# Weights and images laid out by the host, and coefficients that land in the mixing operand itself

### Which function is being tuned?

```python
def _sht(x):
    xf = jnp.fft.rfft(x, axis=-1) * (np.sqrt(TWO_PI) / NLON)
    return jnp.einsum('lmj,bcjm->bclm', P_ANA, xf)
def _isht(c):
    g = jnp.einsum('lmj,bclm->bcjm', P_SYN, c) * (1.0 / np.sqrt(TWO_PI))
    return jnp.fft.irfft(g, n=NLON, axis=-1) * NLON
...
# _ln_c(v): v less its mean, over its deviation, along the last axis
x_ft = _sht(_ln_c(x))
top = einsum('bixy,ioxy->boxy', x_ft[:, :, :32, :32], w1)   # complex
bot = einsum('bixy,ioxy->boxy', x_ft[:, :, -32:, :32], w2)  # complex
x = x + _isht(top and bot in degrees 0..31 and 32..63)
# then, not touched: a nibble shift by opcode, spiking attention with
# eight heads, and a mixture of eight experts (top 2 of 8) per token
```

### Which lines change?

The host hands in x as rows with their payload columns (the token number and a zero) already in place, so one transfer per batch has 4352 contiguous bytes per partition where it had rows of 512 bytes. The four weight arrays become one, laid out by chunk and partition with 16 KB contiguous in each. The coefficients in DRAM change from quarter-major to channel-major, and are loaded straight into the block operand, 8 KB per partition; VectorE and ScalarE only make the rotated rows, and the zero rows are set once in each of three buffers. SyncE now issues the coefficient loads, ScalarE still the stores. The mixing matmuls swap their operands: weights stationary, coefficients moving. So mixed orders have another order of rows and columns, which the loads of gin and the synthesis' evacuation follow.

```diff
-LW = 8
-WS = 2
+WS = 4
+SB = 3
...
-    coef = nc.dram_tensor("coefficients", [M // MQ, H, L, MQ * RB], F32, kind="Internal").ap()
+    coef = nc.dram_tensor("coefficients", [H, L, M // MQ, MQ * RB], F32, kind="Internal").ap()
...
-        wc = sb("wc", [P, WS, O, LW, M], at=both)
+        wc = sb("wc", [P, WS, LQ, M // 4, P], at=both)
...
+        def load_w(eng, n):
+
+            eng.dma_start(wc[:, n % WS].rearrange("p l m k -> p (l m k)"), t["mixing_weights"][n]).then_inc(s_w[n % WS], 16)
...
-                        sp.dma_start(x_sb[:, b * HP:(b + 1) * HP, 0:C], x_view[b]).then_inc(s_x[b % 2], 16)
+                        sp.dma_start(x_sb[:, b * HP:(b + 1) * HP, :], t["token_rows"][b]).then_inc(s_x[b % 2], 16)
...
-                            act.dma_start(coef[2 * m2 // MQ].rearrange("(ih ip) l f -> (ip l) ih f", ip=2),
-                                          quarter(n).rearrange("p ih m f -> p ih (m f)")).then_inc(s_cw[k], 16)
+                            act.dma_start(coef.rearrange("(ih ip) l q f -> (ip l) q ih f", ip=2)[:, n],
+                                          quarter(n).rearrange("p ih m f -> p ih (m f)")).then_inc(s_cw[n % 2], 16)
...
-                    for n in range(WS * LW // LQ, NCH):
-                        sp.wait_ge(s_mm, n - WS * LW // LQ + 1)
-                        load_late(sp, n)
+                    def load_coef(n):
+                        for half in range(2):
+                            sp.dma_start(sblk[64 * half:64 * half + H, n % SB, half].rearrange("i l m f -> i (l m f)"),
+                                         coef[:, half * L2 + n * LQ:half * L2 + (n + 1) * LQ].rearrange("i l q f -> i (l q f)"))\
+                                .then_inc(s_cc[n % SB], 16)
+
+                    for n in range(SB):
+                        load_coef(n)
+                    for n in range(NCH):
+                        if n + SB < NCH:
+                            sp.wait_ge(s_mm, n + 1)
+                            load_coef(n + SB)
+                        if n + WS < NCH:
+                            load_w(sp, n + WS)
...
-                        for l in range(LQ):
-                            dst = sblk[64:128, k, l, :, RB:2 * RB].rearrange("p (q m) f -> p q m f", q=M // MQ)
-                            src = coefc[64:96, k, :, l]
-                            nc.scalar.activation(dst[0:32], src, ACT.Copy)
-                            nc.scalar.activation(dst[32:64, :, :, 0:B], src[:, :, :, B:RB], ACT.Copy, scale=-1.0)
-                            ins = nc.scalar.activation(dst[32:64, :, :, B:RB], src[:, :, :, 0:B], ACT.Copy)
-                            if l % 2:
-                                ins.then_inc(s_sa, 1)
+                    def rotated(n):
+                        act.wait_ge(s_cc[n % SB], n // SB * 32 + 32)
+                        for l in range(0, LQ, 2):
+                            src, dst = sblk[64:96, n % SB, 1, l:l + 2], sblk[96:128, n % SB, 1, l:l + 2]
+                            nc.scalar.activation(dst[:, :, :, 0:B], src[:, :, :, B:RB], ACT.Copy, scale=-1.0)
+                            nc.scalar.activation(dst[:, :, :, B:RB], src[:, :, :, 0:B], ACT.Copy).then_inc(s_sa, 1)
...
-                            ins = nc.tensor.matmul(ps_m[:, half, t, :], sblk[:, n % 2, l, m:m + 4].rearrange("p m f -> p (m f)"),
-                                                   wc[:, c % WS, :, n * LQ % LW + l, m:m + 4], start=True, stop=True)
+                            ins = nc.tensor.matmul(ps_m[:, half, t, :], wc[:, n % WS, l, m, :],
+                                                   sblk[:, n % SB, :, l, 4 * m:4 * m + 4].rearrange("p h m f -> p h (m f)"),
+                                                   start=True, stop=True)
```

VectorE's part of the operand is cut in the same way. In the synthesis only access patterns differ:

```diff
-            return copy(orders[:, 2 * at:2 * at + 2, :, :, j],
-                        ps_g[:, n2 % 2].rearrange("p m (r bh) -> p m r bh", r=2))
+            return copy(orders[:, 2 * at:2 * at + 2, :, :, :, j],
+                        ps_g[:, n2 % 2].rearrange("p m (h r b) -> p m r b h", h=HP, r=2))
...
-                            src = mixed[op].rearrange("l (j h r) f -> j h l (r f)", j=4, h=2)[j, half]
+                            src = mixed[half].rearrange("l (j op o) f -> j op l (o f)", j=4, op=2)[j, op]
```

More of the change, by code:

```diff
@@ L92, in spectral_tables @@
         "pair_number": np.tile(np.arange(PAIRS), (P, 1)).astype(np.float32),
-        "token_row": (np.arange(NTILES)[None, :] * P + np.arange(P)[:, None]).astype(np.int32),
         "token_before": np.triu(np.ones((P, P)), 1).astype(np.float32),
@@ L119, in build @@
         minus_half = sb("minus_half", [P, 2 * HP])
-        x_view = t["x"].rearrange("b (hp ip) w c -> b (ip w) hp c", ip=2)
         slots = nc.dram_tensor("slots", [SLOT_TILES * P, XW], F32, kind="Internal").ap()
@@ L126, in build @@
         s_par = sem("norm_parameters_loaded")
-        mixed = spectral_conv(nc, t, sb, pb, sem, x_sb, ident, minus_half, x_view, routing, par_rows, s_par)
+        mixed = spectral_conv(nc, t, sb, pb, sem, x_sb, ident, minus_half, routing, par_rows, s_par)
         routing.allocate(sb)
@@ L202, in inverse_deviation, with spectral_conv @@
     return nc.gpsimd.tensor_tensor(tmp[:, 3, :], tmp[:, 2, :], minus_half[:, 0:tmp.shape[2]], ALU.pow)
-def spectral_conv(nc, t, sb, pb, sem, x_sb, ident, minus_half, x_view, routing, par_rows, s_par):
-    spectral_w = [t["L0_conv_w1r"], t["L0_conv_w1i"], t["L0_conv_w2r"], t["L0_conv_w2i"]]
-    coef = nc.dram_tensor("coefficients", [M // MQ, H, L, MQ * RB], F32, kind="Internal").ap()
+def spectral_conv(nc, t, sb, pb, sem, x_sb, ident, minus_half, routing, par_rows, s_par):
+    coef = nc.dram_tensor("coefficients", [H, L, M // MQ, MQ * RB], F32, kind="Internal").ap()
     mixed = nc.dram_tensor("mixed", [2, L2, P, M // 4 * 16], F32, kind="Internal").ap()
     with ExitStack() as both:
-        wc = sb("wc", [P, WS, O, LW, M], at=both)
+        wc = sb("wc", [P, WS, LQ, M // 4, P], at=both)
         s_w = [sem(f"mix_weights_{k}") for k in range(WS)]
[L217 to L232, removed]
+        def load_w(eng, n):
+            eng.dma_start(wc[:, n % WS].rearrange("p l m k -> p (l m k)"), t["mixing_weights"][n]).then_inc(s_w[n % WS], 16)
         with ExitStack() as a:
@@ L241, in spectral_conv @@
             tmp = sb("tmp", [P, 2, 4, HP], at=a)
-            token = sb("token", [P, NTILES], I32, at=a)
             ps_t = pb("ps_t", [P, 2, G * P], at=a)
@@ L249, in spectral_conv @@
             s_pana = sem("a_legendre_loaded")
-            s_token = sem("a_token_rows_loaded")
             s_x = [sem("x_loaded_0"), sem("x_loaded_1")]
@@ L262, in spectral_conv, with quarter @@
             s_cw = [sem("coefficients_stored_0"), sem("coefficients_stored_1")]
+            def quarter(q):
+                if q < 2:
+                    return c1[:, q]
+                done = f_sb[:, (q - 2) * MQ:(q - 1) * MQ].rearrange("p m q r b -> p (m q r b)")
+                return done.rearrange("p (ih m f) -> p ih m f", ih=HP, m=MQ)
             with nc.Block() as block:
@@ L268, in _ @@
                     sp.dma_start(efwd[:, :], t["fourier_forward"]).then_inc(s_const, 16)
-                    sp.dma_start(token[:, :], t["token_row"]).then_inc(s_token, 16)
                     for b in range(B):
@@ L321, in _ @@
                             inverse_deviation(nc, tmp[:, k], minus_half).then_inc(s_rstd, 1)
-                    pool.wait_ge(s_token, 16)
                     nc.gpsimd.memset(routing.zero[:, :], 0.0).then_inc(routing.s_zero, 1)
@@ L325, in _ @@
                     nc.gpsimd.memset(routing.zero[:, ROW:ROW + 1].bitcast(I32), TOKENS).then_inc(routing.s_zero, 1)
-                    nc.gpsimd.memset(x_sb[:, :, ROW + 1], 0.0)
-                    nc.gpsimd.tensor_copy(x_sb[:, :, ROW].bitcast(I32), token[:, :])
                 @block.tensor
@@ L385, in _ @@
                                     .then_inc(s_yT, 1)
[L387 to L391, removed]
                     for m2 in range(M // 2):
                         n = 2 * m2 // MQ
-                        k = n % 2
                         act.wait_ge(s_leg, m2 + 1)
@@ L402, in _ @@
                             act.wait_ge(s_c1, m2 + 1)
-                            act.dma_start(coef[2 * m2 // MQ].rearrange("(ih ip) l f -> (ip l) ih f", ip=2),
-                                          quarter(n).rearrange("p ih m f -> p ih (m f)")).then_inc(s_cw[k], 16)
+                            act.dma_start(coef.rearrange("(ih ip) l q f -> (ip l) q ih f", ip=2)[:, n],
+                                          quarter(n).rearrange("p ih m f -> p ih (m f)")).then_inc(s_cw[n % 2], 16)
         with ExitStack() as a:
-            coefc = sb("coefc", [P, 2, M // MQ, LQ, MQ, RB], at=a)
-            sblk = sb("sblk", [P, 2, LQ, M, 2 * RB], at=a)
-            mo = sb("mo", [P, 2, 2, LQ * M // 4, 16], at=a)
+            sblk = sb("sblk", [P, SB, 2, LQ, M, RB], at=a)
+            mo = sb("mo", [P, 2, 2, LQ * M // 4, RB], at=a)
```

(73 more changed lines are left out.)

### Where does the old version spend its time?

The page is one execution under the profiler, slowest core; times in us unless marked ns, Lnnn a source line. Parts: engine busy times, 40 slices in busy tenths (PEclk is TensorE's granted clock), DMA queues, the critical chain, the costliest instruction groups (busy, mean ns, idle before and its releaser), DMA issues. The chain is left out here.

```text
span 1289.1 us, 23769 instructions
## 1 busy us (share of the span) xinstructions
PE 991.3 (77%) x6627; PEld 835.3 (65%) x6628; DVE 857.2 (66%) x2738; ACT 653.0 (51%) x1398; POOL 562.6 (44%) x730
## 2 busy tenths in 40 slices
PE   9948756876677676868676353099999999999997
PEld 7838744654455564656565243088888888888886
DVE  7707633666579898897984756066666666666665
ACT  3427732454858877686755332044444444444443
POOL 3410000121122565755664668535555555555553
PEclk9968977977878878777787555599999999999999
DMA  9997966940010010000000001101111111111110
GB/s 263 229 249 154 240 164 156 269 118 20 20 50 20 20 45 23 29 15 23 21 16 27 20 24 35 61 23 44 42 48 48 50 41 48 46 50 48 49 34 7
DMA packets 111892, 93.12 MB, mean 72 GB/s; under 512 B 7980, under 2 KB 100524, under 8 KB 111049
## 3 DMA queue, kind: packets, MB, share of 16 engines
q1 hardware_dynamic: 83753, 62.28, 20.5%
q0 software_dynamic: 9056, 17.33, 4.1%
q10 hardware_dynamic: 19008, 12.59, 3.7%
HBM read 55.61 MB, written 38.32 MB: 73 GB/s over the span
## 5 line engine op out<-in xcount | busy, mean ns | idle before, releaser
L1734 POOL DMA_INDIRECT out_dram<-res,index x155 | 155.1, 1000 | 215.9 <-DVE res L1800 188.1
L1843 ACT ACTIVATE sil<-ps_h 128x512 f32<-128x512 f32 x155 | 92.5, 597 | 253.1 <-PE ps_h L1895 253.1
L1765 DVE TENSOR_TENSOR act_rows<-ps_h,sil 128x512 f32<-128x512 f32 x155 | 107.2, 692 | 131.9 <-ACT sil L1843 131.9
L1914 PE MATMUL ps_y<-r_raw,aT 128*128 x1240 | 163.8, 275 | 0.0
L161 POOL DMA_INDIRECT slots<-x_sb,r_pos x128 | 131.1, 1025 | 51.2 <-issue 36.0
L1914 PEld LDWEIGHTS ps_y<-r_raw,aT 128*128 128x128 f32 x1240 | 150.7, 192 | 0.1
L1893 PE MATMUL ps_h<-r_raw,uTh 128*128 x310 | 136.5, 440 | 1.9 <-DVE uTl L1759 1.6
L1894 PE MATMUL ps_h<-r_raw,uTh 128*128 x310 | 123.6, 399 | 0.0
L1895 PE MATMUL ps_h<-r_raw,uTl 128*128 x310 | 121.9, 393 | 0.0
L1093 PE MATMUL ps_q<-wqkv,zT 128*128 128x256 f32 x256 | 114.8, 541 | 0.0
L1205 POOL TENSOR_TENSOR x_sb<-x_sb,sy 128x256 f32<-128x256 f32 x64 | 43.7, 683 | 137.0 <-ACT sy L1351 136.8
(11 more groups left out here) (242 smaller groups left out, 2459.5 us busy)
## 6 DMA issues: line engine op xcount, KB each, us to landing
slots<-zero SPq DMA_DIRECT2D x4, 2652.0 KB, 23.6
pay<-slots SPq DMA_DIRECT2D x39, 272.0 KB, 2.8
coefc<-coefficients ACTq DMA_DIRECT2D x16, 256.0 KB, 6.3
mixed<-mo ACTq DMA_DIRECT2D x16, 256.0 KB, 8.8
gin<-mixed SPq DMA_DIRECT2D x16, 256.0 KB, 14.9
r_raw<-in_L_ffn_W SPq DMA_DIRECT2D x8, 508.0 KB
out_dram<-res,index POOLq DMA_INDIRECT x155, 2.2
pana<-in_legendre_analysis SPq DMA_DIRECT2D x1, 2048.0 KB, 12.3
```

What stands on the lines that cost most here:

```text
L1734: nc.gpsimd.indirect_dma_start(out_rows, bass.IndirectOffsetOnAxis(at, 0), res[:, m % RES, :], None, bounds_check=TOKENS - 1, oob_is_err=F ...
L1765: nc.vector.tensor_tensor(act_rows[:, k], ps_h[:, k, :, DFF:], sil[:, k], ALU.mult).then_inc(s_act, 1)
L1843: nc.scalar.activation(sil[:, k], ps_h[:, k, :, 0:DFF], ACT.Silu).then_inc(s_sil, 1)
L1914: ins = nc.tensor.matmul(dst, aT[:, k, (2 * e + h) * P:(2 * e + h + 1) * P], raw[:, 4 + h, col], start=(h == 0), stop=(h == 1))
```

### What were the times without the change?

| What | Value |
|---|---|
| median of 3 runs | 1293.12 us (1289.17 to 1298.66) |
| span of the profiled execution | 1289.1 us |
| analysis block | 0 to 93.3 us |
| mixing block | 93.3 to 187.7 us |
| PE busy, whole span | 991.3 us (77%) |
| mixing matmuls (L535), busy | 66.1 us |
| ScalarE building the operand (L498, L499, L500), busy | 20.0 + 13.2 + 12.7 us |
| VectorE building it (L454, L455, L456), busy | 13.3 + 9.1 + 8.8 us |
| evacuation of the mixing, VectorE (L466) and ScalarE (L510) | 22.0 and 18.8 us |
| granted TensorE clock, 60 to 78, 78 to 90, 100 to 110 us | 0.82, 0.64, 0.73 |

### What did the forecast say?

The front stages delay the expert stage that sets the end; TensorE was to limit mixing. Analysis 12, image load 1, first operand 1.5 and mixing 17 sum to 31.5 us off 1293: 1262 us, range 1250 to 1278.

### What happened to the run time?

Change in run time: -0.45%.

The changed kernel takes 1286.73 us as the median of 20 runs (1273.92 to 1290.90), the kernel before 1289.59 us (20 runs, 1287.75 to 1298.66). The ratio is 0.9955 with a 95% interval of 0.9934 to 0.9977: half a per cent faster, where 2.4% were forecast (from 1293 us, the median of three runs). The profiled execution has a span of 1278.2 us, against 1289.1 before; it is one of the five shortest of the changed kernel's 20.

What follows compares the result with a forecast made beforehand.

Steps and rivals of the forecast that it cites:

- Analysis block: Front of the kernel: without ScalarE's two stalls in issuing coefficient stores, the block ends near 81 us, 12 us less.
- The reason given for the faster weights: Weight loads ahead of mixing: 16 KB rows instead of 1 KB, so 8.4 MB need some 22 us, not over 40.
- Image load: Load of x at the front: long rows give about 1 us, as VectorE paces that stage.
- Building the first operand: Before the first mixing matmul: only the rotated half of the blocks is left to build, 1.5 us less.
- Mixing: Mixing block's matmuls: TensorE becomes the limit, 81 us fall to 64, its slower start included, 17 us less.
- TensorE's own part: Mixing matmuls: 3.81 us for half a chunk, 61 us for sixteen halves, 64 us with the slower start.
- ScalarE's shorter building: Mixing: ScalarE's building per chunk shrinks from 5.7 to 2.4 us, making ScalarE shorter than TensorE's 7.6 us.
- the DMA term: Mixing loads and stores: the same 16.8 MB, half of them at nearly twice the rate, take about 55 us.
- The strongest way to be slower: Mixing: 2 MB weight chunks hold up coefficients queued behind; mixing ends after 187 us, kernel about 1300 us; slower 0.03.

### Why was the prediction wrong?

**The outcome.** Forecast were 1262 us, 31.5 us less than before; measured were 1286.73 us against 1289.59, a ratio of 0.9955. In the profiled executions the front of the kernel gained about 14 us in the analysis block and lost half of it in the mixing block. The main cause is that stores of the mixed orders, in rows of 512 bytes from ScalarE's queue, starved beside the new loads of late weights in rows of 16 KB from SyncE's queue: a store issued at 98.87 us held its buffer to 127 us, and TensorE stood still for 19.73 us, and for 3.74 us two chunks on. With the late weights left out (the last four chunks mixed with the weights of the first four) the mixing block took 72.8 us instead of 101.0 and the kernel 1259.33 us; with the same bytes in rows of 2 KB, in eight transfers, 85.2 us and 1269.92 us.

**Analysis block, forecast 12 us less: the size was right.** The reasoning was that ScalarE would no longer stand 5.02 and 4.82 us in the issue of coefficient stores, as the weights would be in before. The block ended at 79.51 us instead of 93.26, 13.75 us less; the issues took 0.37 us, with the weights in by 51 us. But the stalls were only 9.1 us of it, and 1.2 us came from an earlier start. The other 3.6 us go with the Legendre matmuls themselves, for which the sum had no term: they were busy for 15.0 us instead of 19.2, at a granted clock of 1.00 (58.2 to 76 us) instead of 0.75 (59.4 to 90 us), where TensorE had stood for 4.56 and 3.84 us behind the stalls (from 68.7 and 79.4 us, a little after the 67 and 77 us of the prediction, when the issues began). So the size is in part luck. The prediction had the stalled issue behind a ring that weight loads fill; the trace before has the weights in SyncE's queue and the stores in ScalarE's, 762 and 602 packets from 70 to 74 us. That the stores drained slowly beside the weights fits the stall, but it was not tried alone.

The reason given for the faster weights, their long rows, was also wrong as a condition: with the early weights in rows of 1 KB, as before the change, but in transfers over all 128 partitions, they moved at 240 to 350 GB/s instead of 190, were in by 60 us, and no store was held up. What made the old loads slow is left among what else they had: transfers onto 32 partitions each, and four arrays read in strides. That late weights in transfers onto 16 partitions went at some 150 GB/s, with the same array and rows that onto 128 reached 430, points to the partitions; this was not tried alone for the early loads. Long rows did add speed: in rows of 16 KB the early weights moved at about 430 GB/s. The Trainium skill, "SBUF — State Buffer", section "Door 1: The DMA port swizzle", says that the rate depends on how many of the memory's ports a transfer's partitions reach, and gives 189 GB/s for partitions 0 to 31 at 1 MiB. The trace before agrees: its 1 MB transfers onto 32 partitions moved 0.76 MB in each of the stretches 41 to 45 and 45 to 49 us, 189 GB/s.

**Image load, forecast 1 us less.** The Legendre matmuls started 1.2 us earlier (58.19 after 59.38). But in the seven profiles with the new image load they started at 57.75 to 59.41 us, so a gain of 1 us is not shown. (The rows of the new image load have 8704 bytes, 16 tiles of 136 numbers, and not the 4352 told of with the change.)

**Building the first operand, forecast 1.5 us less: nothing came.** From the first coefficient load to the first mixing matmul it took 7.4 us before and 7.57 us after. ScalarE had its half ready early, but VectorE cleared three buffers, 1.76 us each, before it made its first rotated rows at 86.08 us. The step looked at the copies that went and not at what VectorE does ahead of them; the two lines of the timeline after:

```profile
84.28 1.76 DVE L432 MEMSET sblk<- 64x2048 f32 x1 [0.38 <-issue]
...
86.08 0.42 DVE L438 TENSOR_SCALAR sblk<-sblk 32x512 f32<-32x512 f32 x1
```

**Mixing, forecast 81 us down to 64: this is the step that failed.** It took 87.3 us (87.08 to 174.40). TensorE's own part was forecast well: its three stretches sum to 63.8 us, and without late weights all eight chunks ran through in 59.09 us, 5 us under the forecast. ScalarE's shorter building also came, four activations of 0.6 us. What failed is the DMA term: "the same 16.8 MB go with half of them at nearly twice the rate: about 55 us", below TensorE's time, hence no wait. It added up bytes and rates as if both queues shared time by bytes. Where both queues were busy, the trace shows them share it by packets. In 111 to 115 us the trace counts 109 packets of each queue, 1.53 MB of weights and coefficients against 0.06 MB of stores; the store got 5% of the engines' time. In the kernel before, the late weights came in rows of 512 bytes, the same as the store's, and equal turns were equal bytes (117 to 121 us: 1022 and 1040 packets, 0.52 MB each); the store was slowed (8.8 us to landing) but not starved. With the change one took 27.7 us. Making one partner's rows 32 times as long took the share from the other.

The other explanations were tested. Too many bytes: refuted, as the same bytes in rows of 2 KB took 15.8 us off the block, and rows of 16 KB sent only after the chunk's store had landed took 14.2 us off. One big transfer that blocks: refuted for most of it, since a single transfer with rows of 2 KB took 12.6 us off, and eight transfers that kept rows of 16 KB (on 16 partitions each, which also made them slow) made the gap 43.97 us and the kernel 1324.87 us. In stretches of 4 us with both queues full the packet counts are again equal (616 and 615 with the single transfer in rows of 2 KB, 119 and 119 with the eight on 16 partitions). The turns leave one part open: from 99 to 103 us the queue of ScalarE, with a store issued at 98.87 us, had no packet beside 88 of SyncE's, and a store issued at 113.05 us before the change had 3 up to 117 us. That first wait of 4 to 5 us is in both kernels, and so is not what the change added.

The Trainium skill, "DMA: Bandwidth & Descriptors", section "Queues, rings and completion order", says that each DMA engine goes round between the queues that have work, and switches at the border of a packet. The trace agrees where it counts 109 and 109, and 133 and 132 packets. The page also has a packet hold typically 9 to 17 descriptors; here the store's packets are counted as single rows of 512 bytes (109 of them for 0.06 MB), one for one of the weights, so for these transfers the count of the trace decides.

**The strongest way to be slower** was seen as a chunk of weights holding up the coefficients queued behind it. The conflict was the right kind, long rows against something that waits, but it hit the other queue: coefficients landed in 5.6 us (median), and once mixing had begun neither VectorE nor ScalarE waited for any.

**From the front to the end.** In the profiled executions 7.2 us gained at the end of the mixing block had become 10.9 us at the end of the kernel, while the medians differ by only 2.9 us. The instructions from the start of the attention stage to the first read of the expert table are the same in all kernels. They took 606.1 us before and 603.6 us in the profile after, but 611.7 to 612.8 us in five of the six variants, 606.4 in the sixth, with TensorE busy for 379 and 382 us in the two short ones with the new layout and 392 to 395 in the long ones. So up to 9 us of a single comparison of spans lies in that stage. Among the kernels with the new layout it goes with TensorE's speed there (granted clock 0.77 in the short ones, 0.75 in the long), but the kernel before had 606.1 us at 0.75. What decides it was not found, nor whether the change makes the longer form more frequent. The runs would fit that: five of the changed kernel's 20 took under 1281 us, the profiled one among them, at a mean granted clock of 0.858 to 0.867, and of the other fifteen all but one had 0.850 to 0.855. So the profile shows more gain than the median. It doesn't touch the main cause, which rests on times within the mixing block.

### What carries over to other kernels?

When two queues are busy at once, count packets and not only bytes: here the queue with the short rows got one row for each long row of the other, so lengthening the rows of a prefetch can starve a small store that somebody waits for. Ask of every small transfer on the path what rows it will meet; either keep the rows of background loads down (2 KB gave most of it back here), or release such a load only when the store has landed, or give the store more buffers (not tried). And when work is removed ahead of a first matmul, look at what else the same engine does before it.

### What did the runs show that was not expected?

- One for one: 109 and 109, 133 and 132, 616 and 615, 119 and 119, 1022 and 1040 packets in 4 us, for rows of 16 KB, 2 KB and 512 bytes alike, with one transfer for a chunk or several.
- A store that meets a busy queue waits for its first packet: issued at 98.87 us it had none up to 103 us. Without the late weights, the store issued at 98.21 us moved its 0.52 MB between 98.5 and 101.5 us.
- An undrained queue can hold the engine that issues: ScalarE stood 12.74 us in issuing the second chunk's stores, while the first's had not landed. That the queue was full is inferred.
- The rate of a load went with its partitions as well as with its rows: 2 MB of weights over 128 partitions moved at about 430 GB/s in rows of 16 KB and 240 to 350 in rows of 1 KB, but over 16 partitions a transfer at some 150 GB/s even in rows of 16 KB.
- The same attention stage takes 604 to 613 us in different executions.
